# First feed-forward of a two-layer network: a second pair of PSUM banks for the gelu input, tiles computed four ahead, and the result added back one group at a time

## The chip, the core and the metric

The kernel runs on one core of one Trainium2 chip. The metric is the device time of one execution in microseconds (us), median of three runs. Engines are named as in the profile: PE is TensorE (matmul; PEld its weight loads), DVE is VectorE, ACT is ScalarE, POOL is GpSimd, SP issues most DMAs. PSUM has eight banks of 128 partitions x 512 float32.

## The reference, cut to what matters

```python
x = x + _L0_conv_ref(_ln_c(x), ...)            # window attention
t = t + _L0_ffn_ref(_ln_t(t), ...)             # the stage that is changed
x = x + _L1_conv_ref(_ln_c(x), ...)            # spectral convolution
t = t + _L1_ffn_ref(_ln_t(t), ...)             # top-2 experts, 682 wide
...
# _L0_ffn_ref: 2048 tokens of 64 values, 8 experts, hidden width 128
probs = softmax(xf @ gate_w + gate_b); cw = the two largest probs of each token, else 0
for each expert e:
    h = gelu(xf @ W1[e] + b1[e])
    out += cw[:, e] * (h @ W2[e] + b2[e])
```

The 2048 tokens are x (2 x 32 x 32 pixels of 64 channels). Each feed-forward and convolution is preceded by a normalization over the channels.

## The kernel before, in words

One program holds all four stages; each engine has its own list of instructions, written by hand, and waits on semaphores. The changed stage is `ffn0`, the first feed-forward. It is dense: all eight experts are computed for all tokens and multiplied by the gate.

The work of `ffn0` is 16 steps t. Step t = 8f + e handles half f of the tokens (1024 of them) and expert e. The 1024 tokens of a half stand as two halves r of 512, one on partitions 0 to 63, one on 64 to 127, so each step has two items it = 2t + r. A step is made of:

- `hidden(t)` on PE (L652): two 64-row float32 matmuls of 512 columns, item r into bank r (banks 0 and 1).
- gelu on ACT (L987): one activation for each item from its bank to an SBUF buffer `g32`, of which there are six (three steps). An item may overwrite a buffer only when the product of the item six before is made (`gm_rdy`). After the two items of a step ACT converts one staged piece of a later stage's weights from float32 to float16 (`expert_stage`, L972), which waits for that piece's DMA.
- `gate_rows(t)` on PE (L661): two float16 matmuls that spread the gate of expert e over 128 partitions, into banks 2 and 3.
- `gated` on DVE (L1356): for each item gelu times gate row, from `g32` and the bank into `gp` (four buffers).
- `outputs(t)` on PE (L675, with four bias matmuls L672 ahead of it where e = 0): the product times W2, added up in bank 4 (f = 0) or 5 (f = 1).

PE issues, for each t, `gate_rows(t)`, `hidden(t + 3)`, `outputs(t - 1)`. It is an in-order list: a wait at one of them holds those behind it. `hidden(t)` waits until the gelu of step t - 1 has read banks 0 and 1:

```python
if t >= 1:
    pe.wait_ge(g_rdy, 2 * t)
```

`gate_rows(t)` waits until DVE has multiplied step t - 1, since that frees banks 2 and 3. Ahead of the loop stand the router's matmuls (L642, into banks 6 and 7), `hidden(0)` to `hidden(2)`, and the transposes of the gates (L690, into bank 6), which wait for DVE's `cws_rdy` (its last operation is L1343).

When a half f is complete, DVE copies the sum from bank 4 + f to SBUF (`keep`, L1362), PE transposes it back in four transposes into bank 6 + f (`turn`, L681), and DVE adds it to x (`add`, L1367) and starts the next normalization for two groups of 256 columns (`centre`: a sum L1166 and a subtraction L1167 for each group). For f = 0 this stands after steps 9 and 10 of the loop, for f = 1 at its end. The convolution's normalization (L1173 on) needs all four groups centred.

Beside this, SP loads the weights of later stages: 16 pieces of 384 KB (`stage`, L391, four buffers) and, with pieces 4 to 11, eight blocks of 1024 KB (L381). Piece n is issued when POOL has subtracted in piece n - 4 (L1112), which follows ACT's conversion of that piece. After piece 15 POOL runs a memset (L1114) and four multiplications (L1118) for the convolution.

The work before `ffn0` (attention) and after it (convolution, second feed-forward) is not touched. After `ffn0` each stage needs the one before it.

Of the kernel before, what the change touches and what calls it, by code (L numbers as in the profile page):

```python
# [34 lines left out]
P = 128  # L35
# [15 lines left out]
def build(nc, inp, out):  # L51
    ctx = ExitStack()
    with ctx:
# [371 lines left out]
        def _(pe):  # L425
# [210 lines left out]
            def ffn0():  # L636
                pe.wait_ge(xs_hi, 2 * NG)
                pe.wait_ge(xs_lo, 2 * NG)
                for j in range(NT):
                    r = j % 2  # L640
                    rows = slice(64 * r, 64 * r + 64)
                    mm = pe.matmul(bank(7 - r)[:, 8 * (j // 2):8 * (j // 2) + 8], XT[rows, (j // 2) * P:(j // 2 + 1) * P],  # L642
                                   small[rows, 0:8], start=True, stop=True)
                mm.then_inc(lg_rdy, 1)

                def hidden(t):
                    f, e = divmod(t, 8)
                    if t >= 1:
                        pe.wait_ge(g_rdy, 2 * t)
                    for r in range(2):  # L650
                        rows = slice(64 * r, 64 * r + 64)
                        pe.matmul(bank(r), W1p[rows, e, :], XW(XT, f)[rows], start=True, stop=True).then_inc(h_rdy, 1)  # L652

                def gate_rows(t):
                    f, e = divmod(t, 8)
                    pe.wait_ge(spread_rdy, f + 1)
                    if t >= 1:
                        pe.wait_ge(gm_rdy, 2 * t)
                    for r in range(2):
                        rows = slice(64 * r, 64 * r + 64)  # L660
                        pe.matmul(bank(2 + r), sel[rows, e, :], spread[rows, f, :, :].rearrange("p j t -> p (j t)"),  # L661
                                  start=True, stop=True).then_inc(gb_rdy, 1)
# [24 lines left out]
                pe.wait_ge(cws_rdy, 2)  # L687
                pe.wait_ge(lg_read, 2)
                for f in range(2):
                    mm = pe.transpose(bank(6).bitcast(F16)[:, f * P:(f + 1) * P],  # L690
                                      cws[:, f, :, :, :, :].rearrange("p r s j e -> p (r s j e)"), ident[:])
# [12 lines left out]
                turn(1)  # L704
# [171 lines left out]
        def _(act):  # L876
# [103 lines left out]
            def ffn0_main():  # L980
                for t in range(16):
                    for it in (2 * t, 2 * t + 1):
                        e = t % 8
                        act.wait_ge(h_rdy, it + 1)
                        if it >= 6:
                            act.wait_ge(gm_rdy, it - 5)
                        act.activation(g32[it % 6], bank(it % 2), ACT.Gelu, bias=b1c[:, e:e + 1]).then_inc(g_rdy, 1)  # L987
                    expert_stage(t)

            def convolution():  # L990
# [158 lines left out]
        def _(dve):  # L1149
# [131 lines left out]
            def top_two(n, o):  # L1281
# [3 lines left out]
                if n == 0:  # L1285
                    for r in range(2):
                        dve.tensor_tensor(lg.rearrange("p (a r) e -> p a r e", r=2)[:, :, r, :],
                                          bank(7 - r)[:, 0:64].rearrange("p (a e) -> p a e", e=8),
                                          g0b.unsqueeze(1).broadcast_to([P, 8, 8]), ALU.add).then_inc(lg_read, 1)
                else:  # L1290
                    dve.tensor_copy(lg, o[:, 0:128].rearrange("p (j e) -> p j e", e=8)).then_inc(lg_read, 1)
# [42 lines left out]
            def ffn0():  # L1334
# [9 lines left out]
                dve.wait_ge(lanes, 2)  # L1344
                dve.wait_ge(ct_rdy, 1)
                for n in range(2):
                    row = bank(6).bitcast(F16)[:, n * P:(n + 1) * P].unsqueeze(1).broadcast_to([P, 4, P])
                    dve.tensor_tensor(spread[:, n, :, :], row, jmask[:].unsqueeze(2).broadcast_to([P, 4, P]),
                                      ALU.mult).then_inc(spread_rdy, 1)

                def gated(it):
                    dve.wait_ge(g_rdy, it + 1)
                    dve.wait_ge(gb_rdy, it + 1)
                    if it >= 4:
                        dve.wait_ge(y_used, it // 2 - 1)
                    dve.tensor_tensor(gp[it % 4], g32[it % 6], bank(2 + it % 2), ALU.mult).then_inc(gm_rdy, 1)  # L1356

                def keep(f):
                    dve.wait_ge(y_used, 8 * f + 8)
                    if f:  # L1360
                        dve.wait_ge(fin_rdy, f)
                    dve.tensor_copy(ysum, bank(4 + f)).then_inc(y_kept, 1)  # L1362

                def add(f):
                    cols = slice(8 * f, 8 * f + 8)
                    dve.wait_ge(fin_rdy, f + 1)
                    dve.tensor_tensor(X[:, cols, :], X[:, cols, :], bank(6 + f).rearrange("p (j c) -> p j c", c=C),  # L1367
                                      ALU.add).then_inc(x_rdy, 1)
                    dve.wait_ge(x_rdy, XD[1] + f + 1)
# [12 lines left out]
            def convolution():  # L1382
                norm(2, centred_before=NG)
# [265 lines left out]
```

## Time and profile before

| what | us |
|---|---|
| time, median of 3 runs | 426.8 (424.53 to 426.81) |
| profiled execution: first to last instruction (span) | 423.1 |
| median less span (launch and end, outside the span) | 3.7 |
| `ffn0`: first hidden matmul to the last `centre` | 131.86 to 192.36 |

The profiled execution has no time of its own on record beside its span; it is set against the median. Rows give a start time in the span, a duration in us, the engine and line, the operation, its tiles and how many instructions the row merges; in brackets stands the idle time of the engine just before and what ended it.

### The profile page before, as it was taken

The numbers are of one execution on the slowest core, as the hardware profiler recorded it, in microseconds if no ns is written. First come the engines' busy times: TensorE is split into PE (matmuls) and PEld (weight loads), VectorE is DVE, ScalarE is ACT, GpSimd is POOL, SyncE is SP. The second block draws the span as 40 slices with busy tenths as digits, with TensorE's granted clock in tenths as the row PEclk, the third lists the DMA queues.
The fourth block names the chain that finished last, engine by engine and source line by source line (L and its number), as shares of the span: only waits on it lengthen the run. The fifth ranks groups of instructions, "written<-read, shape, count | busy, mean of one in ns | idle before, by whom it ended". The sixth has DMA issues, their size and how long they took to land.

```text
span 423.1 us, 13743 instructions
## 1 busy us (share of the span) xinstructions
PE 301.0 (71%) x5349; PEld 202.8 (48%) x5349; DVE 283.7 (67%) x590; ACT 218.6 (52%) x426; POOL 169.6 (40%) x128
## 2 busy tenths in 40 slices
PE   0369979989647699762857804165999999999950
PEld 0356657455434122212757703133777777777740
DVE  2873955599985535759240397952888888887853
ACT  3646627667434577535552436000767676676740
POOL 5200082267210456499200040005366666666540
PEclk9999989999955599995559976555999999999985
DMA  4105649340034799400002502001011111111004
GB/s 148 46 4 121 139 149 193 114 152 5 5 115 159 273 398 412 159 2 0 2 2 66 220 0 99 0 0 32 25 35 36 39 33 37 33 39 32 32 14 152
DMA packets 31178, 37.20 MB, mean 88 GB/s; under 512 B 20964, under 2 KB 23524, under 8 KB 29716
## 3 DMA queue, kind: packets, MB, share of 16 engines
q1 hardware_dynamic: 28628, 32.55, 23.6%
q0 software_dynamic: 2496, 3.84, 3.0%
q8 instruction: 45, 0.74, 0.7%
q14 instruction: 9, 0.07, 0.1%
HBM read 29.33 MB, written 7.14 MB: 86 GB/s over the span
## 4 chain that ended last, share of the span: by engine, by line
PE 35%; DVE 12%; issue 4%; ACT 2%; DMA 2%; POOL 1%; SPq 1%; DVEq 0%; POOLq 0%; ACTq 0%
PE ps L836 16%; PE ps L848 5%; PE ps L747 2%; PE ps L804 2%; PE ps L760 2%; DVE arena L1167 1%; PE ps L849 1%; DVE arena L1186 1%; PE ps L821 1%; ACT arena L1004 1%; PE ps L438 1%; PE ps L731 1%; PE ps L780 1%; PE ps L722 1%; DVE arena L1449 1%
## 5 line engine op out<-in xcount | busy, mean ns | idle before, releaser
L836 PE MATMUL ps<-arena 128*128 128x128 f16 x936 | 74.6, 226 | 5.1 <-DVE arena L1505 2.8
L1043 ACT ACTIVATE arena<-ps 128x384 f32<-128x384 f32 x78 | 38.2, 490 | 66.4 <-PE ps L836 66.4
L836 PEld LDWEIGHTS ps<-arena 128*128 x936 | 54.5, 99 | 19.5 <-issue 12.4
L1132 POOL DMA_INDIRECT arena<-rows_x,arena x39 | 38.0, 973 | 52.8 <-DVE arena L1464 40.6
L1505 DVE TENSOR_TENSOR arena<-ps,arena 128x384 f32<-128x384 f32 x78 | 43.5, 558 | 20.1 <-ACT arena L1043 15.8
L1144 POOL DMA_INDIRECT parts<-arena x39 | 38.4, 984 | 35.2 <-DVE arena L1492 32.8
L1091 POOL TENSOR_TENSOR arena<-arena 128x1024 f32<-128x1024 f32 x8 | 23.1, 2910 | 55.9 <-DMA arena<-c_dram 55.9
L1488 DVE TENSOR_TENSOR arena<-arena 128x384 f16<-128x384 f32 x78 | 42.8, 549 | 0.1
L1112 POOL TENSOR_TENSOR arena<-arena 64x768 f16<-64x768 f32 x16 | 26.3, 1641 | 39.6 <-ACT arena L972 39.6
L848 PE MATMUL ps<-arena 128*128 x234 | 38.2, 228 | 2.0 <-DVE arena L1492 1.6
L1028 ACT CAST arena<-arena 128x384 f16<-128x384 f32 x78 | 39.2, 503 | 0.0
L438 PE MATMUL ps<-ident,arena 128*128 128x128 f16 x96 | 11.0, 308 | 37.9 <-DVE arena L1186 36.2
L849 PE MATMUL ps<-arena 128*128 x234 | 35.4, 193 | 0.0
L1356 DVE TENSOR_TENSOR arena<-arena,ps 128x512 f32<-128x512 f32 x32 | 20.6, 684 | 18.5 <-PE ps L661 17.9
L1257 DVE RECIPROCAL arena<-arena 128x512 f32<-128x512 f32 x8 | 26.7, 3344 | 4.8 <-ACT arena L944 4.8
L438 PEld LDWEIGHTS ps<-ident,arena 128*128 128x128 f16 x96 | 9.8, 144 | 39.1 <-DVE arena L1186 22.0
L848 PEld LDWEIGHTS ps<-arena 128*128 128x128 f16 x234 | 22.3, 96 | 11.2 <-issue 3.1
L987 ACT ACTIVATE arena<-ps,small 128x512 f32<-128x512 f32 x32 | 20.2, 683 | 13.5 <-PE ps L652 10.8
L652 PE MATMUL ps<-arena 64*128 64x512 f32 x64 | 22.5, 784 | 5.1 <-ACT arena L987 5.0
L849 PEld LDWEIGHTS ps<-arena 128*128 128x128 f16 x234 | 23.1, 99 | 0.0
L492 PE MATMUL ps<-arena 64*32 64x128 f32 x1024 | 20.4, 286 | 3.2 <-issue 1.9
L1122 POOL TENSOR_TENSOR arena<-arena 128x3072 f16<-128x3072 f32 x1 | 6.0, 6016 | 39.0 <-ACT arena L1019 39.0
(207 smaller groups left out, 623.9 us busy)
## 6 DMA issues: line engine op xcount, KB each, us to landing
arena<-in_wc SPq DMA_DIRECT2D x8, 1024.0 KB, 8.0
arena<-in_w SPq DMA_DIRECT2D x16, 384.0 KB, 5.6
c_dram<-arena SPq DMA_DIRECT2D x32, 128.0 KB, 2.8
arena<-c_dram SPq DMA_DIRECT2D x16, 256.0 KB, 4.6
arena<-in_w SPq DMA_DIRECT2D x1, 1536.0 KB, 8.6
arena<-in_numbers SPq DMA_DIRECT2D x1, 1024.0 KB, 9.6
rows_x<-arena SPq DMA_DIRECT2D x1, 1024.0 KB, 3.9
arena<-parts SPq DMA_DIRECT2D x8, 128.0 KB, 2.5
```

What stands on the lines that cost most here:

```text
L438: mm = pe.transpose(dst[:, j * P:(j + 1) * P], xrow[:, 4 * g + j, s, :], ident[:])
L836: mm = pe.matmul(bank(2 * w + half)[:, c * P:(c + 1) * P], wt.rearrange("p a n -> p (a n)"), xb[b % 2][:, i * P:(i + 1) * P], start=(i == ...
L848: pe.matmul(o[:, 0:2 * C], fh[n][:, cs], wt, start=(half == 0 and c == 0), stop=False)
L849: mm = pe.matmul(o[:, 0:C], fl[n][:, cs], wt[:, 0:C], start=False, stop=(half == 1 and c == 2))
L1028: act.copy(fh[2 * odd + half], f32[half]).then_inc(gg_hi, 1)
L1043: act.activation(s32[half], bank(half)[:, 0:HALF], ACT.Silu).then_inc(s_rdy, 1)
L1112: pool.tensor_tensor(half, stage[n % 4][64:P], half, ALU.subtract).then_inc(st_done, 1)
L1132: pool.indirect_dma_start(xg[b % 4], None, rows_x, bass.IndirectOffsetOnAxis(ap=row_i[:, b:b + 1], axis=0)).then_inc(gathered[b % 4], 16)
L1144: pool.indirect_dma_start(parts, bass.IndirectOffsetOnAxis(ap=dst_i[:, b:b + 1], axis=0), ys[b % 4], None).then_inc(added[b % 2], 16)
L1257: dve.reciprocal(rsc[cg % 2], rsc[cg % 2]).then_inc(scale_rdy, 1)
L1488: dve.tensor_tensor(fl[n], f32[half], fh[n], ALU.subtract).then_inc(gg_lo, 1)
L1505: dve.tensor_tensor(f32[half], bank(2 + half)[:, 0:HALF], s32[half], ALU.mult).then_inc(gg_rdy, 1)
```

## The change

Items alternate between two pairs of banks for the gelu input (`hbank`: banks 0 and 1 for even t, 6 and 7 for odd t), so `hidden(t)` waits for the gelu of step t - 2, and PE issues it four steps ahead (`hidden(t + 4)`; four ahead of the loop). The router's logits move to banks 3 and 2, the transposed gates to bank 5. Gate rows stay in banks 2 and 3, except steps 13 (banks 0 and 1) and 14 (banks 6 and 7), which wait for gelus in place of DVE's product; step 15 waits for the product of step 12. The turned sums go to bank 4 (their second half for f = 1 to bank 6), with a semaphore for each half. The add and the centring are done one group at a time: group 0 after step 10, group 1 after step 12, groups 2 and 3 at the end, and the last `keep` is done in two halves.

```diff
-        XD = {1: 2, 2: 2 + 2, 3: 2 + 2 + 2}
+        XD = {1: 2, 2: 2 + 4, 3: 2 + 4 + 2}
+        def hbank(it):
+            return bank(it % 2 + 6 * (it // 2 % 2))
+        def gbank(it):
+            return bank(it % 2 + {13: 0, 14: 6}.get(it // 2, 2))
...
                 def hidden(t):
-                    if t >= 1:
-                        pe.wait_ge(g_rdy, 2 * t)
+                    if t >= 2:
+                        pe.wait_ge(g_rdy, 2 * t - 2)
-                        pe.matmul(bank(r), W1p[rows, e, :], XW(XT, f)[rows], start=True, stop=True).then_inc(h_rdy, 1)
+                        pe.matmul(hbank(2 * t + r), W1p[rows, e, :], XW(XT, f)[rows], start=True, stop=True).then_inc(h_rdy, 1)
...
                 def gate_rows(t):
-                    if t >= 1:
-                        pe.wait_ge(gm_rdy, 2 * t)
+                    if t in (13, 14):
+                        pe.wait_ge(g_rdy, 2 * t + 4)
+                    elif t >= 1:
+                        pe.wait_ge(gm_rdy, 2 * (13 if t == 15 else t))
-                        pe.matmul(bank(2 + r), sel[rows, e, :], ...
+                        pe.matmul(gbank(2 * t + r), sel[rows, e, :], ...
...
                 def turn(f):
                     pe.wait_ge(y_kept, f + 1)
                     for j in range(4):
-                        mm = pe.transpose(bank(6 + f)[:, j * P:(j + 1) * P], ysum[:, j * P:(j + 1) * P], identF[:])
-                    mm.then_inc(fin_rdy, 1)
+                        if f and j == 2:
+                            pe.wait_ge(y_kept, 3)
+                        o = bank(6 if f and j >= 2 else 4)
+                        mm = pe.transpose(o[:, j * P:(j + 1) * P], ysum[:, j * P:(j + 1) * P], identF[:])
+                        if j % 2:
+                            mm.then_inc(fin_rdy, 1)
...
-                for t in range(3):
+                for t in range(4):
                     hidden(t)
                 pe.wait_ge(cws_rdy, 2)
-                pe.wait_ge(lg_read, 2)
...
-                    if t + 3 < 16:
-                        hidden(t + 3)
+                    if t + 4 < 16:
+                        hidden(t + 4)
...
                 def keep(f):
                     dve.wait_ge(y_used, 8 * f + 8)
-                    if f:
-                        dve.wait_ge(fin_rdy, f)
-                    dve.tensor_copy(ysum, bank(4 + f)).then_inc(y_kept, 1)
+                    for half in range(1 + f):
+                        cols = slice(256 * half, 256 * half + 512 // (1 + f))
+                        dve.tensor_copy(ysum[:, cols], bank(4 + f)[:, cols]).then_inc(y_kept, 1)
-                def add(f):
-                    cols = slice(8 * f, 8 * f + 8)
+                def add(g):
+                    cols = slice(4 * g, 4 * g + 4)
...
-                    centre(2, (2 * f, 2 * f + 1))
+                    centre(2, (g,))
...
                     if t == 9:
                         keep(0)
-                    if t == 10:
-                        add(0)
+                    if t in (10, 12):
+                        add(t // 2 - 5)
                 keep(1)
-                add(1)
+                add(2)
+                add(3)
```

On PE the opening of `ffn0` reads, before (L652 is `hidden`, L690 the transposes of the gates, L661 `gate_rows`):

```order
L652 MATMUL ps<-arena 128x512 [waits ld_f0]
L652 MATMUL ps<-arena 128x512
L652 MATMUL ps<-arena 128x512 [waits g_ready]
L652 MATMUL ps<-arena 128x512
L652 MATMUL ps<-arena 128x512 [waits g_ready]
L652 MATMUL ps<-arena 128x512
L690 MATMUL ps<-ident,arena 128x128 [waits logits_read,gates_split]
```

and now (L660 is `hidden`, L704 the transposes):

```order
L660 MATMUL ps<-arena 128x512 [waits ld_f0]
L660 MATMUL ps<-arena 128x512 x3
L660 MATMUL ps<-arena 128x512 [waits g_ready]
L660 MATMUL ps<-arena 128x512
L660 MATMUL ps<-arena 128x512 [waits g_ready]
L660 MATMUL ps<-arena 128x512
L704 MATMUL ps<-ident,arena 128x128 [waits gates_split]
```

Two steps instead of one are issued without a wait for a gelu, and four steps instead of three stand ahead of the transposes.

On DVE the end of the loop reads, before (L1356 is `gated`, L1362 `keep`, L1367 `add`, L1166 and L1167 `centre`):

```order
L1356 TENSOR_TENSOR arena<-arena,ps 128x512 [waits y_used,gate_rows_ready,g_ready] x2
L1367 TENSOR_TENSOR arena<-arena,ps 128x512 [waits y_turned]
L1166 TENSOR_REDUCE mu<-arena 128x4 [waits x_ready]
L1167 SCALAR_TENSOR_TENSOR arena<-mu,arena 128x256 [waits vec_step]
L1166 TENSOR_REDUCE mu<-arena 128x4
L1167 SCALAR_TENSOR_TENSOR arena<-mu,arena 128x256 [waits vec_step]
L1356 TENSOR_TENSOR arena<-arena,ps 128x512 [waits y_used,gate_rows_ready,g_ready] x10
L1362 COPY arena<-ps 128x512 [waits y_turned,y_used]
```

and now (L1370 `gated`, L1376 `keep`, L1381 `add`, L1180 and L1181 `centre`):

```order
L1370 TENSOR_TENSOR arena<-arena,ps 128x512 [waits y_used,gate_rows_ready,g_ready] x2
L1381 TENSOR_TENSOR arena<-arena,ps 128x256 [waits y_turned]
L1180 TENSOR_REDUCE mu<-arena 128x4 [waits x_ready]
L1181 SCALAR_TENSOR_TENSOR arena<-mu,arena 128x256 [waits vec_step]
L1370 TENSOR_TENSOR arena<-arena,ps 128x512 [waits y_used,gate_rows_ready,g_ready] x4
L1381 TENSOR_TENSOR arena<-arena,ps 128x256 [waits y_turned]
L1180 TENSOR_REDUCE mu<-arena 128x4 [waits x_ready]
L1181 SCALAR_TENSOR_TENSOR arena<-mu,arena 128x256 [waits vec_step]
L1370 TENSOR_TENSOR arena<-arena,ps 128x512 [waits y_used,gate_rows_ready,g_ready] x6
L1376 COPY arena<-ps 128x256 [waits y_used]
L1376 COPY arena<-ps 128x256
```

Group 1 now stands four products later than group 0, with six products behind it instead of ten. ACT, POOL and SP keep their lists; only the banks that gelu reads change.

## Rows read from the trace of the kernel before

**Rows 1.** Page of the profile: span, and granted TensorE clock in 40 slices

```profile
span 423.1 us, 13743 instructions
...
PEclk9999989999955599995559976555999999999985
```

**Rows 2.** Waits, 128 to 193 us: in total, times, longest

```profile
PEld ps L652 <- ACT arena L987: 11.4, 12, 3.7
ACT arena L987 <- PE ps L652: 10.8, 12, 1.6
```

**Rows 3.** Timeline, one of the steps in the middle of the loop

```profile
156.98 1.26 ACT L987 ACTIVATE arena<-ps,small 128x512 f32<-128x512 f32 x2 [0.49 <-PE ps L652]
157.89 0.39 PE L661 MATMUL ps<-arena 64*128 64x512 f16 x2
158.13 0.83 ACT L972 CAST arena<-arena 128x768 f16<-128x768 f32 x1
158.30 1.13 PE L652 MATMUL ps<-arena 64*128 64x512 f32 x4
158.37 1.28 DVE L1356 TENSOR_TENSOR arena<-arena,ps 128x512 f32<-128x512 f32 x2 [1.19 <-PE ps L661]
159.36 1.08 PE L675 MATMUL ps<-arena 128*64 128x512 f32 x4
159.46 1.26 ACT L987 ACTIVATE arena<-ps,small 128x512 f32<-128x512 f32 x2 [0.49 <-PE ps L652]
```

**Rows 4.** Timeline of PE, the step whose hidden matmuls waited for nothing

```profile
171.41 0.39 PE L661 MATMUL ps<-arena 64*128 64x512 f16 x2
171.64 1.02 PE L652 MATMUL ps<-arena 64*128 64x512 f32 x4
172.59 1.08 PE L675 MATMUL ps<-arena 128*64 128x512 f32 x4
173.60 0.39 PE L661 MATMUL ps<-arena 64*128 64x512 f16 x2
```

**Rows 5.** Timeline, the opening of the stage

```profile
131.86 2.08 PE L652 MATMUL ps<-arena 64*128 64x512 f32 x4
136.05 2.08 PE L652 MATMUL ps<-arena 64*128 64x512 f32 x4 [2.11 <-ACT arena L987]
139.53 0.23 DVE L1343 TENSOR_TENSOR arena<-arena 128x64 f16<-128x64 f32 x1
141.49 0.40 PE L690 MATMUL ps<-ident,arena 128*128 128x128 f16 x2
142.83 0.61 PE L661 MATMUL ps<-arena 64*128 64x512 f16 x2 [0.95 <-DVE arena L1348]
```

**Rows 6.** Timeline, the add and centring inside the loop

```profile
173.10 0.68 DVE L1367 TENSOR_TENSOR arena<-arena,ps 128x512 f32<-128x512 f32 x1
175.06 1.64 POOL L1112 TENSOR_TENSOR arena<-arena 64x768 f16<-64x768 f32 x1 [0.25 <-ACT arena L972]
175.46 1.52 DVE L1167 SCALAR_TENSOR_TENSOR arena<-mu,arena 128x256 f32<-128x256 f32 x1
176.91 1.27 DVE L1356 TENSOR_TENSOR arena<-arena,ps 128x512 f32<-128x512 f32 x2
```

**Rows 7.** SP's issues of pieces 4 and 12; landing times of L391; DMA in the loop

```profile
138.45 0.33 SPq L391 DMA_DIRECT2D arena<-in_w  x1
163.19 8.54 SPq L391 DMA_DIRECT2D arena<-in_w  x4
DMA to landing us min/median/max: 3.2/5.6/9.1
156.00:160.00 4.00, 3.98 (x18) 0.91 (x17) 2.46 (x4) 3.01 (x5) 2.60 (x2) 1.00 1.04 417
```

**Rows 8.** Timeline, the end of the stage

```profile
187.83 0.69 DVE L1362 COPY arena<-ps 128x512 f32<-128x512 f32 x1 [1.18 <-PE ps L675]
191.24 1.12 DVE L1167 SCALAR_TENSOR_TENSOR arena<-mu,arena 128x256 f32<-128x256 f32 x1
```

More of the change, by code:

```diff
@@ L641, in ffn0 @@
                     rows = slice(64 * r, 64 * r + 64)
-                    mm = pe.matmul(bank(7 - r)[:, 8 * (j // 2):8 * (j // 2) + 8], XT[rows, (j // 2) * P:(j // 2 + 1) * P],
+                    mm = pe.matmul(bank(3 - r)[:, 8 * (j // 2):8 * (j // 2) + 8], XT[rows, (j // 2) * P:(j // 2 + 1) * P],
                                    small[rows, 0:8], start=True, stop=True)
@@ L656, in gate_rows @@
                     pe.wait_ge(spread_rdy, f + 1)
-                    if t >= 1:
-                        pe.wait_ge(gm_rdy, 2 * t)
+                    if t in (13, 14):
+                        pe.wait_ge(g_rdy, 2 * t + 4)
+                    elif t >= 1:
+                        pe.wait_ge(gm_rdy, 2 * (13 if t == 15 else t))
                     for r in range(2):
                         rows = slice(64 * r, 64 * r + 64)
-                        pe.matmul(bank(2 + r), sel[rows, e, :], spread[rows, f, :, :].rearrange("p j t -> p (j t)"),
+                        pe.matmul(gbank(2 * t + r), sel[rows, e, :], spread[rows, f, :, :].rearrange("p j t -> p (j t)"),
                                   start=True, stop=True).then_inc(gb_rdy, 1)
@@ L680, in turn @@
                     for j in range(4):
-                        mm = pe.transpose(bank(6 + f)[:, j * P:(j + 1) * P], ysum[:, j * P:(j + 1) * P], identF[:])
-                    mm.then_inc(fin_rdy, 1)
+                        if f and j == 2:
[4 more added lines that the diff above has]
+                            mm.then_inc(fin_rdy, 1)
                 pe.wait_ge(ld_f0, LD_F0)
-                for t in range(3):
+                for t in range(4):
                     hidden(t)
                 pe.wait_ge(cws_rdy, 2)
-                pe.wait_ge(lg_read, 2)
                 for f in range(2):
-                    mm = pe.transpose(bank(6).bitcast(F16)[:, f * P:(f + 1) * P],
+                    mm = pe.transpose(bank(5).bitcast(F16)[:, f * P:(f + 1) * P],
                                       cws[:, f, :, :, :, :].rearrange("p r s j e -> p (r s j e)"), ident[:])
@@ L986, in ffn0_main @@
                             act.wait_ge(gm_rdy, it - 5)
-                        act.activation(g32[it % 6], bank(it % 2), ACT.Gelu, bias=b1c[:, e:e + 1]).then_inc(g_rdy, 1)
+                        act.activation(g32[it % 6], hbank(it), ACT.Gelu, bias=b1c[:, e:e + 1]).then_inc(g_rdy, 1)
                     expert_stage(t)
@@ L1287, in top_two @@
                         dve.tensor_tensor(lg.rearrange("p (a r) e -> p a r e", r=2)[:, :, r, :],
-                                          bank(7 - r)[:, 0:64].rearrange("p (a e) -> p a e", e=8),
+                                          bank(3 - r)[:, 0:64].rearrange("p (a e) -> p a e", e=8),
                                           g0b.unsqueeze(1).broadcast_to([P, 8, 8]), ALU.add).then_inc(lg_read, 1)
@@ L1346, in ffn0 @@
                 for n in range(2):
-                    row = bank(6).bitcast(F16)[:, n * P:(n + 1) * P].unsqueeze(1).broadcast_to([P, 4, P])
+                    row = bank(5).bitcast(F16)[:, n * P:(n + 1) * P].unsqueeze(1).broadcast_to([P, 4, P])
                     dve.tensor_tensor(spread[:, n, :, :], row, jmask[:].unsqueeze(2).broadcast_to([P, 4, P]),
@@ L1355, in gated @@
                         dve.wait_ge(y_used, it // 2 - 1)
-                    dve.tensor_tensor(gp[it % 4], g32[it % 6], bank(2 + it % 2), ALU.mult).then_inc(gm_rdy, 1)
+                    dve.tensor_tensor(gp[it % 4], g32[it % 6], gbank(it), ALU.mult).then_inc(gm_rdy, 1)
                 def keep(f):
                     dve.wait_ge(y_used, 8 * f + 8)
-                    if f:
-                        dve.wait_ge(fin_rdy, f)
-                    dve.tensor_copy(ysum, bank(4 + f)).then_inc(y_kept, 1)
-                def add(f):
-                    cols = slice(8 * f, 8 * f + 8)
-                    dve.wait_ge(fin_rdy, f + 1)
-                    dve.tensor_tensor(X[:, cols, :], X[:, cols, :], bank(6 + f).rearrange("p (j c) -> p j c", c=C),
+                    for half in range(1 + f):
[3 more added lines that the diff above has]
+                    cols = slice(4 * g, 4 * g + 4)
+                    dve.wait_ge(fin_rdy, g + 1)
+                    dve.tensor_tensor(X[:, cols, :], X[:, cols, :],
+                                      bank(6 if g == 3 else 4)[:, g % 2 * 256:g % 2 * 256 + 256].rearrange("p (j c) -> p j c", c=C),
                                       ALU.add).then_inc(x_rdy, 1)
-                    dve.wait_ge(x_rdy, XD[1] + f + 1)
-                    centre(2, (2 * f, 2 * f + 1))
+                    dve.wait_ge(x_rdy, XD[1] + g + 1)
+                    centre(2, (g,))
                 for t in range(16):
```

## The prediction

> **What bounds the kernel now.** I read the page first for the span and the clock, then the waits of the stage, then single steps in the timeline, then the DMA. The span is 423.1 us; the engine clock row shows PE at half speed from about 116 to 148 us and again after 190, and at full speed in between [rows 1]. The stage runs from 131.86 to 192.36 us [rows 5, 8].
>
> The two largest waits between PE and ACT are one ring: PE's hidden matmuls wait 11.4 us for gelu and gelu waits 10.8 us for the hidden matmuls [rows 2]. One step shows it. Gelu runs 156.98 to 158.24, the hidden matmuls of a later step start at 158.30 and last 1.13 to 159.43, gelu starts again at 159.46: 0.06 + 1.13 + 0.03 + 1.26 = 2.48 us, and 159.46 - 156.98 is 2.48 [rows 3]. ACT idles 0.49 of it, DVE 1.19. PE has no visible gap, but its hidden matmuls start 0.41 after the gate rows (157.89 to 158.30) where they waited and 0.23 after them (171.41 to 171.64) in a step where they did not; without the wait a step takes 173.60 - 171.41 = 2.19 us [rows 4]. So the ring costs 0.29 us a step over what PE itself needs. That is the first thing to see: the gain to be had in the middle of the loop is small, although the waits add up to 22 us.
>
> **Part 1, the opening.** PE's hidden matmuls of step 1 start at 136.05 after 2.11 us of waiting for the first gelu [rows 5]. The gates are split at 139.53 + 0.23 = 139.76, but their transposes start at 141.49, behind the hidden matmuls of step 2 [rows 5]. Now steps 0 and 1 need no wait, so four steps of 2.08 end at 131.86 + 8.32 = 140.2 (steps 2 and 3 wait for gelus that end about when PE arrives), and the transposes start at about 140.1: 1.4 us earlier. The gate rows of step 0 follow 1.34 later, as before, at 141.4 in place of 142.83. If hidden matmuls ran faster, 139.76 would be the bound and the gain 1.7; if the second gelu comes late it is 0.5 less. I take 1.4. The moved banks of logits and transposes and the dropped wait for the logits cost nothing: those were long read.
>
> **Part 2, the loop to step 9.** PE alone would allow 2.19. A longer ring remains: ACT may overwrite a `g32` buffer only when the product three steps back is made. From a gate row's start DVE starts 0.48 later (157.89 to 158.37), its first item takes 0.65, gelu of three steps on takes 1.26 + 0.06, then 0.06 to the hidden matmuls of two steps after that, which stand behind the next gate row, and 1.06 + 1.01 of PE to the gate row after it [rows 3, 4]. That is 2.5 + 2.07 = 4.6 for two steps, 2.30 a step. Against 2.48 this gives 0.18 for each of seven steps, 1.3; I take 1.0, for seven even steps are more than a loop with a conversion, biases and DMA waits in it keeps. With part 1, and nothing for steps 1 and 2 at half clock, the gate rows of step 9 come at 167.8 - 2.4 = 165.4.
>
> **Part 3, the end of the loop.** Two paths lead to the gate rows of step 12, the first by the DMA. ACT converts piece 12 ahead of the gelu of step 13, and the hidden matmuls of step 15 need that gelu. Piece 12 is issued at 163.19 and lands 9.1 later, at 172.3 [rows 7]. It stands in a full queue: the DMA moves 417 GB/s at a share of 1.04 [rows 7]. Faster steps issue pieces sooner but do not widen the DMA. Piece 4 lands at 138.45 + 3.2 = 141.65 [rows 7]; eight pairs of 1.44 MB (384 + 1024 KB) at 417 GB/s take 27.7 us more, so piece 12 can't land before 169.3. Before, it took 3 us longer, as the queue was not full in the first steps; with pieces 5 to 8 issued one to three us sooner it fills. I take 170.2; the ends are 169.3 and 172.3.
>
> From there: conversion 0.8 (171.0), gelu 1.28 (172.3), hidden 1.06, outputs 1.01, gate rows of step 12 at 174.4. The other path: gate rows of step 9 at 165.4, products and `keep` to 168.0, turn, gate rows of step 10 at 169.1, products to 170.9, add and centring of group 0 to 172.8, products of step 11 to 174.1, gate rows at 174.2. They meet, so neither alone decides.
>
> From 174.4: DVE's products of step 12, 0.49 + 1.29 (176.2); add and centring of group 1, 1.9 (178.1); products of steps 13 to 15 without a wait for PE, since their gate rows have their own banks, 3.8 (181.9); last outputs 1.15, `keep` at 183.1. Before it was at 187.83 [rows 8], so 4.7 is gained. In it is the old hole: DVE was held by an add and two centrings from 173.10 to 176.91, 3.81 us [rows 6]. The same work is now two holes of 1.9, the first partly under PE's work.
>
> The price of a hole is the uncertain term. Add 0.42, sum 0.42, subtraction 0.42 at best, makes 1.3; the subtraction at 175.46 took 1.52, and POOL's subtraction ran 175.06 to 176.70 beside it, so the hole can be 2.4 [rows 6]. I take 1.9. The Trainium skill (SBUF — State Buffer, "SBUF: two separate sides") says that VectorE with two SBUF inputs and GpSimd take a shared pair of ports exclusively for a whole instruction. The trace agrees: 1.52 is 1.24 until POOL's end plus about 0.3 to 0.4. By that rule alone a subtraction could wait up to POOL's 1.64, and both holes would be at worst 2.9.
>
> **Part 4, after the last output.** From 187.83 to 192.36, 4.53 us: copy, four transposes, add, and two centrings, of which the last subtraction took 1.12 [rows 8] in place of 0.42. In halves: copy 0.42, two transposes 0.45, then DVE runs add, sum, subtraction twice, six times 0.44: 3.5 us, or 4.2 with the same slow subtraction. POOL's work moves earlier with ACT's, so I take 4.2: the end at 187.3 in place of 192.36. 0.3 of gain here; ends 0 and 1.0.
>
> **The sum.** 4.7 + 0.3 is 5.0, or 5.1 unrounded (192.36 - 187.3). All of it lies before the convolution, whose loads have landed by then (the last pieces are issued from 163.19 to 171.73 [rows 7]), so the rest of the program shifts by the same amount: span 418.0. The median stands 3.7 above the span, so 421.7 us, against 426.8. The runs before spread over 2.3 us, and about 1% (4.3 us) is what a measurement of this kernel can tell from no change: the forecast is just beyond it.
>
> **The rivals.**
>
> 1. *The DMA keeps its times.* Piece 12 lands at 172.3 again, and ACT is held there: everything after moves 2.1 later than in my sum, gain 3.0, 423.8 us. For it: 417 GB/s at a share of one [rows 7]. Against it: the first steps issue sooner. The Trainium skill (DMA: Bandwidth & Descriptors, "Specifications") gives about 358 GB/s as the limit of HBM for a core; the trace shows 417, so the measurement decides. By 358 piece 12 would land at about 173.9, and this rival would hold with 425.4.
>
> 2. *It does less than it says: the loop keeps 2.48.* If gelu is paced by the `g32` ring in a worse phase than I reckon, only the opening gains, gate rows of step 9 at 166.4, and DVE's path to step 12 is 1.0 late: gain 4.1, 422.7 us.
>
> 3. *The clock.* PE now has no gaps in its first four steps, where it had 2.11 us before step 1 [rows 5]. If the clock rises to full speed several us before 150, the steps at half clock (2.08 for hidden matmuls where 1.13 is possible) shrink, and DVE's path gains up to 3. But the DMA bound holds at 169.3, which leaves 0.9 more: gain 6.0, and 6.7 with the cheap holes: 420.5.
>
> 4. *Slower.* The same clock the other way. PE's work comes in thicker pieces with a wait for the transposes and the first products between them (about 1 us at 140.6 and again before step 5's hidden matmuls). If the clock then stays at 1.2 GHz into the loop, a step costs 0.4 + 1.8 + 1.7 = 3.9 instead of 2.3: 1.6 a step, so from four such steps on the change loses. With six it is 9.6 - 5.1 = 4.5 slower, 431.3 us. Against it: the clock rose at 150 in the middle of the same dense work, and PE is now at least as busy.
>
> **How the numbers follow.** Forecast 0.56, rival 1 0.19, rival 2 0.13, rival 3 0.08, rival 4 0.04. The forecast's own spread is about 1.3 (the holes 1.3 to 2.4, landing 169.3 to 172.3, the next clock rise in the convolution). Faster by over 1% needs 422.5 or less: 0.7 of the forecast (0.39), 0.5 of rival 2 (0.06), all of rival 3 (0.08), a tenth of rival 1 (0.02): 0.55. Slower by over 1% is rival 4 in its full size, 0.03. The rest, 0.42, is within 1%. The range goes from 419.3 (rival 3 and 1.2 of spread) to 425.4 (rival 1 with its worst holes).
>
> **What would show it.** Right, if in the new trace the transposes of the gates start near 140.1; the steps in the middle of the loop take 2.2 to 2.35, with PE hardly waiting for gelu; the conversion of piece 12 waits for its DMA until 169.5 to 171; products of steps 13 to 15 follow each other at 1.3; `keep` starts near 183 and the last subtraction ends near 187.3. Wrong, if steps stay at 2.48, if piece 12 lands after 172, if the clock rises elsewhere than near 150, or if the stages after 192 us change their own length.

## The result, and the profile after

The changed kernel took 420.49 us (median of 4 runs, 420.0 to 423.81) against 426.74 before: ratio 0.9886, 95% interval 0.9836 to 0.9935, so 1.1% faster. The forecast was 421.7, range 419.3 to 425.4. Its span is 418.7 us:

```profile
span 418.7 us, 13744 instructions
...
PEclk9999989999955699895559955555999999999985
```

Each run of the changed kernel lies 2.1 us above its span (420.82 for this one), where I had set 3.7 between the span and the median before: the profiled execution before was about 1.6 us quicker than its median.

Spans of two executions are not enough here. The first hidden matmul starts at 130.22 where it started at 131.86 [rows 5], in code that no edit touches, and in the profiles below it starts anywhere from 130.2 to 134.3; what follows the stage takes 228.1 to 231.9. I therefore compare the stage alone: from the first hidden matmul to the end of the last centring subtraction, 60.5 us before [rows 5, 8] and 58.3 in the changed kernel. Only 2.2 of the 4.4 us between the spans were made in the stage; 1.6 lie ahead of it and 0.5 behind it.

**The opening.** The timeline of the changed kernel (L1355 and L1357 split the gates, L704 transposes them, L672 is `gate_rows`):

```profile
135.52 1.42 DVE L1332 TENSOR_TENSOR arena<-arena,sm 128x128 f32<-128x128 f32 x1
...
137.04 1.72 POOL L1126 TENSOR_TENSOR arena<-arena 64x768 f16<-64x768 f32 x1 [0.25 <-ACT arena L986]
137.30 1.52 DVE L1355 CAST arena<-arena 128x64 f16<-128x64 f32 x1
138.93 1.64 POOL L1126 TENSOR_TENSOR arena<-arena 64x768 f16<-64x768 f32 x1 [0.16 <-ACT arena L986]
139.00 1.63 DVE L1355 CAST arena<-arena 128x64 f16<-128x64 f32 x1
140.94 0.40 PE L704 MATMUL ps<-ident,arena 128*128 128x128 f16 x2 [3.52 <-DVE arena L1357]
142.28 0.61 PE L672 MATMUL ps<-arena 64*128 64x512 f16 x2 [0.94 <-DVE arena L1362]
```

The transposes come 10.7 us after the first hidden matmul, before 9.6 [rows 5]: 1.1 later, not 1.4 earlier. Two casts of 128 x 64 elements take 1.52 and 1.63 us, each until a POOL subtraction that runs beside it ends. In the kernel before, the same two casts were short:

```profile
138.94 0.20 DVE L1341 CAST arena<-arena 128x64 f16<-128x64 f32 x1
...
139.31 0.18 DVE L1341 CAST arena<-arena 128x64 f16<-128x64 f32 x1
```

The operation at L1332 is long too (it takes 0.29 us where POOL is idle), but it was as long before (L1318 there, 1.41 us at 137.16, beside POOL's subtraction in piece 0), so it is no part of the difference.

**The middle** (L672 `gate_rows`, L660 `hidden`, L1001 gelu):

```profile
148.16 0.39 PE L672 MATMUL ps<-arena 64*128 64x512 f16 x2
150.35 0.39 PE L672 MATMUL ps<-arena 64*128 64x512 f16 x2
150.76 1.13 PE L660 MATMUL ps<-arena 64*128 64x512 f32 x4
151.62 1.28 ACT L1001 ACTIVATE arena<-ps,small 128x512 f32<-128x512 f32 x2 [0.19 <-DVE arena L1370]
152.83 0.39 PE L672 MATMUL ps<-arena 64*128 64x512 f16 x2
153.06 1.02 PE L660 MATMUL ps<-arena 64*128 64x512 f32 x4
155.02 0.39 PE L672 MATMUL ps<-arena 64*128 64x512 f16 x2
```

Steps alternate between 2.19 (148.16 to 150.35) and 2.48 (150.35 to 152.83): in every second one the hidden matmuls wait for gelu (0.41 us after the gate rows in place of 0.23), and a gelu waits 0.19 us for DVE's product, which is what frees its `g32` buffer: the longer ring of the prediction. From step 2 to 9 it is 16.2 us, 2.32 a step (forecast 2.30).

**The end of the loop.** The waits of the stage, then the timeline (L986 conversion, L399 issue of a piece, L686 `outputs`, L1370 `gated`):

```profile
ACT arena L1001 <- DVE arena L1370: 7.8, 5, 4.9
ACT arena L986 <- DMA arena<-in_w: 4.8, 3, 2.1
```

```profile
160.04 9.77 SPq L399 DMA_DIRECT2D arena<-in_w  x4
...
166.91 0.83 ACT L986 CAST arena<-arena 128x768 f16<-128x768 f32 x1 [1.48 <-DMA arena<-in_w]
...
171.01 0.83 ACT L986 CAST arena<-arena 128x768 f16<-128x768 f32 x1 [2.10 <-DMA arena<-in_w]
...
171.28 0.42 DVE L1181 SCALAR_TENSOR_TENSOR arena<-mu,arena 128x256 f32<-128x256 f32 x1
...
173.06 1.84 PE L660 MATMUL ps<-arena 64*128 64x512 f32 x4 [1.64 <-ACT arena L1001]
...
174.84 1.98 PE L686 MATMUL ps<-arena 128*64 128x512 f32 x4
...
177.22 1.28 DVE L1370 TENSOR_TENSOR arena<-arena,ps 128x512 f32<-128x512 f32 x2 [4.33 <-PE ps L672]
```

Piece 12 is issued 29.8 us after the first hidden matmul (before 31.3) and converted 40.8 after it (before, landing at 40.4 [rows 5, 7]): 1.5 us sooner into the queue, not sooner out of it. The DMA itself was not behind. From 4 to 38 us after the start it moved 353 GB/s, or 12.0 MB, where it had moved 345 GB/s, or 11.7 MB, before (first line changed, second before; the columns are told below):

```profile
134.22:168.22 34.00, 28.41 (x115) 7.64 (x116) 21.10 (x34) 23.27 (x36) 18.55 (x12) 0.88 0.90 353
...
135.86:169.86 34.00, 30.49 (x112) 7.75 (x112) 18.02 (x34) 23.01 (x36) 18.19 (x12) 0.79 0.89 345
```

The eight pairs and piece 12 are 11.9 MB. As many bytes as that had moved by 38 us, yet piece 12 came 2.8 us later. Then PE's matmuls take 1.84 and 1.98 where 1.13 and 1.08 are usual. The windows show why (columns: us; busy time of PE, PEld, DVE, ACT and POOL; granted clock as a share of 2.4 GHz; DMA share; GB/s):

```profile
172.00:173.00 1.00, 0.00 (x0) 0.00 (x0) 0.90 (x2) 1.00 (x3) 1.00 (x1) 1.00 0.10 40
173.00:174.00 1.00, 0.94 (x4) 0.30 (x4) 0.00 (x0) 1.00 (x3) 0.75 (x2) 0.67 0.02 9
174.00:175.00 1.00, 1.00 (x6) 0.16 (x4) 0.00 (x0) 1.00 (x3) 1.00 (x1) 0.50 0.00 0
```

PE idles through 172 to 173, held by ACT, held by the DMA, and the clock falls to 1.2 GHz. DVE idles 4.33 us. The gate rows of step 12 come 46.5 us after the start, as before.

**The tail:** from there the products of steps 13 and 14 follow each other without a wait, that of step 15 waits 0.35 us for PE, and the end is shorter:

```profile
179.67 2.48 DVE L1370 TENSOR_TENSOR arena<-arena,ps 128x512 f32<-128x512 f32 x4
182.50 1.28 DVE L1370 TENSOR_TENSOR arena<-arena,ps 128x512 f32<-128x512 f32 x2 [0.35 <-PE ps L672]
...
184.97 0.76 DVE L1376 COPY arena<-ps 128x256 f32<-128x256 f32 x2 [1.18 <-PE ps L686]
...
188.07 0.42 DVE L1181 SCALAR_TENSOR_TENSOR arena<-mu,arena 128x256 f32<-128x256 f32 x1
```

From `keep` to the last subtraction 3.5 us, before 4.5 [rows 8].

### The profile page after: what moved, and what is told of

Its sections match the earlier page's. It is cut to its first block, busy times and chain, and to the rows that moved or that the text cites. A ratio compares the mean times of both kernels' runs of the same rounds, so it can differ in the third digit from the quotient of the medians.

```text
span 418.7 us, 13744 instructions
## 1 busy us (share of the span) xinstructions
PE 300.4 (72%) x5349; PEld 202.9 (48%) x5349; DVE 283.9 (68%) x593; ACT 218.5 (52%) x426; POOL 169.8 (41%) x128
## 4 chain that ended last, share of the span: by engine, by line
PE 59%; DVE 20%; issue 7%; DMA 5%; ACT 5%; SPq 3%; POOL 1%; DVEq 0%; POOLq 0%; ACTq 0%
PE ps L850 16%; PE ps L862 5%; PE ps L500 5%; PE ps L468 3%; DMA arena<-in_w 3%; PE ps L761 2%; PE ps L686 2%; PE ps L818 2%; PE ps L581 2%; PE ps L774 2%; PE ps L541 2%; DVE arena L1200 2%; PE ps L594 2%; DVE arena L1271 2%; PE ps L613 2%
## 5 line engine op out<-in xcount | busy, mean ns | idle before, releaser
L1057 ACT ACTIVATE arena<-ps 128x384 f32<-128x384 f32 x78 | 38.3, 491 | 66.7 <-PE ps L850 66.7
L850 PEld LDWEIGHTS ps<-arena 128*128 x936 | 54.8, 99 | 19.5 <-issue 12.6
L862 PE MATMUL ps<-arena 128*128 x234 | 38.1, 227 | 2.0 <-DVE arena L1508 1.6
L446 PE MATMUL ps<-ident,arena 128*128 128x128 f16 x96 | 10.9, 305 | 36.1 <-DVE arena L1200 35.0
L1370 DVE TENSOR_TENSOR arena<-arena,ps 128x512 f32<-128x512 f32 x32 | 20.5, 684 | 17.7 <-PE ps L672 15.9
L1001 ACT ACTIVATE arena<-ps,small 128x512 f32<-128x512 f32 x32 | 20.4, 689 | 10.5 <-DVE arena L1370 7.8
L660 PE MATMUL ps<-arena 64*128 64x512 f32 x64 | 21.8, 771 | 3.0 <-ACT arena L1001 2.8
```

The costliest lines, as they stand in the source:

```text
L850: mm = pe.matmul(bank(2 * w + half)[:, c * P:(c + 1) * P], wt.rearrange("p a n -> p (a n)"), xb[b % 2][:, i * P:(i + 1) * P], start=(i == ...
L862: pe.matmul(o[:, 0:2 * C], fh[n][:, cs], wt, start=(half == 0 and c == 0), stop=False)
L1057: act.activation(s32[half], bank(half)[:, 0:HALF], ACT.Silu).then_inc(s_rdy, 1)
```

## The experiments

Times named "after the start" count from the first hidden matmul of the same profile; "stage" is as above. Runs of the kernel before lay between 423.7 and 430.6 us, so ratios tell kernels apart by a per cent or so; the length of the stage in a trace shows smaller things, in one execution each. The two profiles of the changed kernel differ by 2.4 us of stage, so a smaller difference between two kernels counts only where the rows show its cause.

The theories: A, the shared DMA queue holds ACT and with it PE at the end of the loop, against B, the ring or the adds set the end; C, POOL's earlier subtractions hold DVE's split of the gates; D, the start of the stage and the fall of the clock are chance.

| kernel | stage | transposes | gate rows 2 | gate rows 12 | last keep | ratio (95%) |
|---|---|---|---|---|---|---|
| before | 60.5 | 9.6 | 18.9 | 46.5 | 56.0 | 1 |
| changed | 58.3 | 10.7 | 17.9 | 46.5 | 54.8 | 0.989 (0.984 to 0.994) |
| changed, again | 55.9 | 10.7 | 17.4 | 44.1 | 52.3 | one run, 419.16 us |
| late blocks | 54.7 | 10.7 | 18.4 | 42.9 | 51.1 | 0.981 (0.972 to 0.990) |
| before, late blocks | 60.2 | 9.6 | 18.9 | 46.2 | 55.7 | 0.999 (0.995 to 1.003) |
| POOL waits for the split | 55.3 | 8.0 | 14.4 | 43.2 | 51.8 | 0.982 (0.975 to 0.990) |
| both | 49.9 | 7.2 | 13.6 | 38.1 | 46.3 | 0.972 (0.964 to 0.980) |
| one pair | 56.6 | 9.6 | 18.9 | 44.5 | 53.1 | 0.988 (0.981 to 0.994) |
| adds whole | 59.8 | 10.7 | 18.9 | 47.8 | 56.3 | 0.990 (0.987 to 0.994) |
| gate rows in 2 and 3 | 57.5 | 10.7 | 18.0 | 44.1 | 53.6 | 0.988 (0.981 to 0.995) |
| both, one pair | 57.1 | 9.6 | 19.5 | 45.3 | 53.6 | 0.985 (0.981 to 0.989) |
| before, both | 62.0 | 9.6 | 19.5 | 46.9 | 57.7 | 1.000 (0.997 to 1.003) |
| both, group 1 after 11 | 49.0 | 7.2 | 13.6 | 38.1 | 45.4 | 0.971 (0.966 to 0.976) |

**Late blocks.** The eight 1024 KB blocks are not needed before the convolution; here they follow the last piece.

```diff
-                if 4 <= n < 12:
-                    load_weights(n - 4)
+                if n == 15:
+                    for m in range(8):
+                        load_weights(m)
```

> The changed kernel, but the eight 1024 KB blocks are issued after piece 15 and not with pieces 4 to 11. Theory A (the shared DMA queue holds ACT and with it PE): pieces land within 5 us of their issue, ACT no longer waits for pieces 10 to 12 (4.8 us of waits go to 0), PE keeps 2.4 GHz to the end of the loop, the gate rows of step 12 come 42.5 to 43.5 us after the first hidden matmul in place of 46.5, the last keep near 51 in place of 54.8, and the whole is 3 to 4.5 us faster than the changed kernel (ratio to the kernel before about 0.980). Theory B (the ring of ACT, DVE and PE or the adds set the end, DMA waits are only their shadow): within 1 us of the changed kernel. The blocks land at the latest about 22 us after piece 15, before the convolution wants them; if they don't, its matmuls wait and the gain is less.

The stage is 54.7 (3.6 and 1.2 less than the two profiles of the changed kernel) and the gate rows of step 12 come at 42.9 after the start. Pieces land in 3.3 us (median; 6.6 in the changed kernel), and no wait of ACT for them is left in the trace, where it had been 4.8 us:

```profile
DMA to landing us min/median/max: 3.0/3.3/6.8
```

The blocks are in by about 194 us, before they are wanted. Theory A holds for the wait; its worth is known only as the 1.2 to 3.6 us of stage, and the ratios of the whole (0.981 and 0.989) have intervals that overlap.

**The same on the kernel before.**

> The kernel before with the same late issue of the eight blocks. Theory A: in the kernel before only 2.1 us of ACT's time went to these waits, and most of it lay beside DVE's long add, so it gains at most 1 us (ratio 0.998 to 1.0). Theory B: the same. If it gains 3 us or more, the DMA and not the pair of banks was the larger limit before the change too.

Stage 60.2, ratio 0.999: before the change the DMA was all but hidden. It became a bound through the change.

**POOL waits for the split of the gates.** One wait for `cws_rdy` ahead of the subtraction of piece 1:

```diff
                 pool.wait_ge(st_hi, n + 1)
+                if n == 1:
+                    pool.wait_ge(cws_rdy, 2)
```

> The changed kernel, but POOL's subtraction in piece 1 waits until DVE has split the gates. Theory C (DVE's two small casts of the split, 1.5 and 1.6 us in the changed kernel and 0.2 before, are held by POOL's subtractions of pieces 1 and 2, which now run earlier): the casts take 0.2 us again, the transposes of the gates start 8 us after the first hidden matmul in place of 10.7, the gate rows of step 0 about 2.7 earlier. The end moves little, 0 to 1 us faster, since the landing of piece 12 is tied to the DMA. Rival (the casts are slow for another reason, such as the clock or ACT's traffic): they stay at 1.5 us and nothing moves.

```profile
141.29 0.20 DVE L1357 CAST arena<-arena 128x64 f16<-128x64 f32 x1
141.52 0.22 DVE L1359 TENSOR_TENSOR arena<-arena 128x64 f16<-128x64 f32 x1
141.67 0.19 DVE L1357 CAST arena<-arena 128x64 f16<-128x64 f32 x1
...
142.17 0.28 PE L704 MATMUL ps<-ident,arena 128*128 128x128 f16 x2 [0.75 <-DVE arena L1359]
142.26 3.24 POOL L1128 TENSOR_TENSOR arena<-arena 64x768 f16<-64x768 f32 x2 [1.47 <-DVE arena L1359]
```

The casts take 0.2 us again and the transposes start 2.8 us sooner, as theory C says. The gate rows of step 2 gain 3.5, not 2.8: the transposes take 0.28 and the next gate rows 0.39 where they took 0.40 and 0.61, as the clock is still up. The stage is 55.3, below both profiles of the changed kernel, by 3.0 and 0.6. The DMA now holds ACT for 7.2 us in five waits. PE idles 1.63 us behind one of them, the clock is down from 32 to 35 us after the start, and the gate rows of steps 8 and 9 come 4.7 us apart. Piece 12 is converted at 39.0, 1.8 and 1.0 sooner than in the changed kernel.

**Both edits together**, with the wait ahead of piece 0:

> Late blocks, and POOL's subtraction in piece 0 and all later ones waits for the split of the gates. Theories A and C together: the gains add, since without the DMA wait an earlier opening reaches the end: 5 to 7.5 us faster than the changed kernel (ratio to the kernel before about 0.973). If the end is bound by something else (DVE's 32 products and adds, or the ring), it is equal to the late blocks alone.

Stage 49.9, 6.0 to 8.4 less than the changed kernel. The gains add to more than their sum in the changed kernel's better profile (1.2 + 0.6): each alone leaves the other bound. Part of the surplus is that the wait stands ahead of piece 0 here: the operation at L1332 (L1335 in this kernel) takes 0.29 us in place of 1.42, and the transposes and the gate rows of step 2 come 0.8 sooner than with the wait ahead of piece 1.

**The changed kernel once more.**

> The changed kernel once more, for one more profile. In the first one the stage took 58.3 us from the first hidden matmul to the last subtraction (60.5 before), and 1.6 us of the 4.4 by which the spans differ lay ahead of the stage, in code that no edit touches. Theory D (the start of the stage is chance, and so is the drop of PE's clock to 1.2 GHz at 173.7 us): the start lies anywhere in 130 to 134 us again, and if the clock doesn't drop near the gate rows of step 12 the stage takes 56 to 57. Rival (the change moves the start by way of code placement): it starts at 130.2 within 0.3. The opening is the same in both: transposes 10.7 us after the first hidden matmul, pieces 10 to 12 waited for.

It starts at 132.93, so theory D holds for the start. The clock stays up at step 15, with PE held 1.01 us instead of 1.64:

```profile
172.93 0.83 ACT L986 CAST arena<-arena 128x768 f16<-128x768 f32 x1 [1.47 <-DMA arena<-in_w]
...
174.97 1.13 PE L660 MATMUL ps<-arena 64*128 64x512 f32 x4 [1.01 <-ACT arena L1001]
...
176.03 1.08 PE L686 MATMUL ps<-arena 128*64 128x512 f32 x4
```

Piece 12 is converted 40.0 after the start. Its 0.8 and the clock, (1.84 - 1.13) + (1.98 - 1.08) = 1.6, are the 2.4 us between the two profiles.

**One pair of banks' worth of lead**: hidden matmuls three ahead, each waiting for the step before.

```diff
-                    if t >= 2:
-                        pe.wait_ge(g_rdy, 2 * t - 2)
+                    if t >= 1:
+                        pe.wait_ge(g_rdy, 2 * t)
...
-                for t in range(4):
+                for t in range(3):
...
-                    if t + 4 < 16:
-                        hidden(t + 4)
+                    if t + 3 < 16:
+                        hidden(t + 3)
```

> The changed kernel, but PE issues the hidden matmuls three steps ahead and each waits for the gelu of the step before, as before the change; the rest of the change stays (gate rows of steps 13 and 14 in other banks, group by group adds). If the second pair of banks is what pays, a step takes 2.48 us again and the stage 60 us, no faster than before. If the adds and the freed gate rows pay, the stage takes 57 to 58.5, near the changed kernel. POOL's subtractions then run later and the casts of the split take 0.2 us each, transposes at 9.6.

The loop is the old one to the hundredth (gate rows of step 9 at 35.9), and the stage is still 56.6: 3.9 less than before. So the adds by group and the freed gate rows bring most of what the change brings, and the second pair 0.8 in one profile of the changed kernel and less than nothing (-1.6) in the other. The ratios say the same: 0.988 without the second pair's lead, 0.989 with it.

**Adds whole**, both groups after step 10:

```diff
-                    if t in (10, 12):
-                        add(t // 2 - 5)
+                    if t == 10:
+                        add(0)
+                        add(1)
```

> The changed kernel with groups 0 and 1 both added and centred after step 10, as one hole of about 2.6 to 3.8 us. I expect it within 1 us of the changed kernel: DVE idles 4.3 us ahead of the products of step 12 there, so the hole after step 10 is covered by the wait for piece 12, and the hole of 1.3 us after step 12, which stands on the path to the end, goes. It may be faster by up to 1.3 us. If splitting the adds was what pays, it is 1 to 2 us slower.

```profile
174.82 1.87 DVE L1181 SCALAR_TENSOR_TENSOR arena<-mu,arena 128x256 f32<-128x256 f32 x1
...
176.66 1.64 POOL L1126 TENSOR_TENSOR arena<-arena 64x768 f16<-64x768 f32 x1 [0.25 <-ACT arena L986]
...
177.51 1.07 DVE L1181 SCALAR_TENSOR_TENSOR arena<-mu,arena 128x256 f32<-128x256 f32 x1
...
178.50 1.27 DVE L1370 TENSOR_TENSOR arena<-arena,ps 128x512 f32<-128x512 f32 x2
...
179.92 0.39 PE L672 MATMUL ps<-arena 64*128 64x512 f16 x2 [1.87 <-DVE arena L1370]
```

My expectation missed: the stage is 59.8, 1.6 to 4.0 slower. The two subtractions each meet a POOL subtraction (1.87 and 1.07 in place of 0.42), the hole is 4.6 us long (173.92 to 178.50), and PE's gate rows of step 12 wait for it, not for the DMA. Part of the gap is chance: the overlaps depend on where POOL stands, piece 12 was converted 41.8 after the start in this execution (40.8 and 40.0 in the changed kernel), and the clock was down from 48 to 52 us.

**Gate rows all in banks 2 and 3:**

```diff
-            return bank(it % 2 + {13: 0, 14: 6}.get(it // 2, 2))
+            return bank(it % 2 + 2)
...
-                    if t in (13, 14):
-                        pe.wait_ge(g_rdy, 2 * t + 4)
-                    elif t >= 1:
-                        pe.wait_ge(gm_rdy, 2 * (13 if t == 15 else t))
+                    if t >= 1:
+                        pe.wait_ge(gm_rdy, 2 * t)
```

> The changed kernel with all gate rows in banks 2 and 3, each waiting for DVE's product of the step before. In the tail a product pair then comes each 1.9 us in place of 1.3 (the kernel before shows 49.2, 51.1, 53.0 for the gate rows of steps 13 to 15): three times 0.6 later, 1.5 to 2 us slower than the changed kernel. If ACT's last gelus set the tail instead, nothing moves.

```profile
182.35 0.39 PE L669 MATMUL ps<-arena 64*128 64x512 f16 x2 [1.40 <-DVE arena L1367]
...
184.25 0.39 PE L669 MATMUL ps<-arena 64*128 64x512 f16 x2 [0.50 <-DVE arena L1367]
```

Gate rows come 1.90 apart again. The gate rows of step 12 stand at 44.1 in this run and in the changed kernel's second one; the last `keep` comes at 53.6 against 52.3: 1.3, and the stage 1.7. Not all of it is the banks: the subtractions of group 1 and of the last group took 0.79 and 0.81 us beside POOL in place of 0.42.

**Both edits with three steps ahead.**

> Late blocks, subtractions waiting for the split, and the rest of the change, but hidden matmuls three ahead with one step's wait, as before the change. The stage took 49.9 us with the second pair of banks and these two edits. If the second pair pays once the DMA and POOL are out of the way, this one takes 2.48 us a step instead of 2.34 (7 steps: 1.0 us) and its opening has the old order (transposes 9.6 after the first hidden matmul in place of 7.15, and one fewer step ahead): 53.5 to 54.5. If the pair pays nothing, 50 to 51.

Stage 57.1 against 49.9: once the DMA and POOL are out of the way the second pair is worth 7.2 us, more than I expected. 5.9 of it is there at the gate rows of step 2 (19.5 against 13.6). 2.5 stand at the transposes already (9.6 against 7.2), which follow a third step of hidden matmuls that waited for gelu; the clock tells of the rest. The page's clock row of the kernel with both edits:

```profile
PEclk9999989999985899995579966555999999999985
```

and of this one:

```profile
PEclk9999999999975589995579875555999999999995
```

Of the slices 12, 13 and 14, counted from 0 (some 125 to 157 us), the first row has 5, 8, 9 and the second 5, 5, 8. In windows of one us the clock rises 3 to 6 us after the start in each profile with four steps ahead, and 18 to 20 us after it in each with three. With POOL held back it stays up past the split, since PE has no long wait there (in the kernel with POOL's wait alone until 32 us, when the DMA holds ACT).

**Both edits on the kernel before.**

> The kernel before with the same two edits (late blocks, subtractions waiting for the split). Its transposes wait for PE's hidden matmuls and not for DVE, so I expect nothing of the second edit and 0.3 us of the first: stage 60.2, ratio 0.998 to 1.0. If the two edits alone gave what they gave on the changed kernel (8.4 and 6 us of stage), it would be near 52 to 54.

Ratio 1.000: neither edit is worth anything without the change. The stage (62.0) is 1.5 longer, with the clock up 1 us later than before and down once more between steps 12 and 13, which are 4.1 apart in place of 2.8.

**Group 1 after step 11**, on top of both edits:

```diff
-                    if t in (10, 12):
-                        add(t // 2 - 5)
+                    if t in (10, 11):
+                        add(t - 10)
```

> Late blocks, subtractions waiting for the split, and group 1 added after step 11 instead of 12. After step 12 DVE is the bound (products of steps 13 to 15 back to back) and the hole of 1.28 us stands on its path; between steps 10 and 12 it idles about 1.0 us a step. Moved there, it delays the gate rows of step 12 by 0.3 to 0.8 and frees 1.28 later: stage 49 to 49.5, 0.4 to 0.9 us faster than with group 1 after step 12. Rival: the second hole so close to the first delays PE by the whole of it, and it is the same or slower.

Stage 49.0, the gate rows of step 12 unmoved at 38.1. The whole kernel took 413.08 us against 425.89 (ratio 0.971), the shortest of all, and 2.9% below the kernel before; over the one with group 1 after step 12 the 0.9 us of stage is all that is shown.

## Why the prediction was right or wrong, point by point

- **The time and its sign** came out (421.7 forecast, 420.5 measured), but the stage gained 2.2 and 4.6 us in two profiles where the sum had 5.1. Three steps of it missed, and that the total came out is in part luck. For the profiled run (420.82) the stage gave 2.9 less than the sum; against that stand 1.6 from a start that came earlier, 0.5 from a shorter rest, and 1.6 because launch and end took 2.1 and not the 3.7 of the sum.
- **Part 1, opening, 1.4 us earlier: wrong.** The step that failed is the bound 139.76 for the split of the gates, taken as fixed. ACT's conversions of pieces 1 and 2 move ahead with their gelus (conversions at 5.9 and 7.8 after the start, before 7.5 and 10.9), POOL's subtractions follow, and meet DVE's casts. I had priced this collision for the centring alone. It costs 2.8 us: with POOL held back the transposes came 8.0 after the start, where the sum had 8.2, and 7.9 if the split alone bound them. The Trainium skill's rule of the shared ports (SBUF — State Buffer, "SBUF: two separate sides") names, beside VectorE instructions with two SBUF inputs, those in a two-port mode. No row shows the mode of the casts; that they end with POOL's instruction to 0.1 us agrees with the rule.
- **Part 2, 2.30 a step: right,** 2.32. The gate rows of step 9 came at 34.2 and 33.7 after the start where the sum had 33.5, though by another way: the opening lost 1.1 and the clock, up at 15 to 16 us after the start and not at 18, gave it back.
- **Part 3, piece 12 at 170.2: wrong,** and rival 1 true. After the start that is 38.3; it came at 40.8 and 40.0, before 40.4. The queue did fill sooner, as I said (12.0 MB by 38 us after the start, before 11.7), and as many bytes as the eight pairs and piece 12 hold (11.9 MB) had moved by then. The step that failed is the next one, that a piece lands as soon as the bytes ahead of it have moved: piece 12 came 2 to 3 us later, while the DMA's share was already falling (0.85 in the 2 us from 38, 0.73 in the next two). Late blocks remove the wait. With POOL held back, where 12.4 MB had moved by 38 us, piece 12 came at 39.0, so the landing is not fixed either.
- **The holes: too dear.** 1.9 each was forecast, 1.25 measured (170.37 to 171.62), since no POOL subtraction lay beside them: 1.3 us better than the sum in both. In other runs one did: the first hole is 2.2 us in the kernel where POOL waits and 2.7 with all gate rows in banks 2 and 3, above the 2.4 that ended my range. The value is chance.
- **The tail: right** but for the 0.35 us that step 15 waits for PE: from the gate rows of step 12 to `keep` 8.2 us, where the sum had 8.7 and the kernel before 9.5. With all gate rows in banks 2 and 3 it is 1.3 longer, 0.4 of that in a slow subtraction.
- **Part 4:** 4.2 taken, 3.5 measured, the cheap end.
- **The clock.** I named two rivals by it and both happened inside one execution: it rose within 6 us of the start, fell while PE waited for the split (137.4 to 140.9), rose again, and fell at 173.7. Neither reached the size of its rival. A pause of PE alone does not decide it. Before the change PE paused 1.87 us here, and the clock stayed at 2.4 GHz to 59 us after the start:

```profile
178.33 0.39 PE L661 MATMUL ps<-arena 64*128 64x512 f16 x2 [1.87 <-DVE arena L1356]
```

- **Rival 2** as put, a loop that stays at 2.48, did not happen. But what I credited to the lead was not its work: the adds and the gate rows brought 3.9 of at most 4.6, and the lead 0.8 at best.
- **Two prices** do not add up as written: rival 3's gains of 6.0 and 6.7 are 420.8 and 420.1 us, not 420.5, and rival 1 with holes of 2.4 ends at 424.8, not 425.4.

What stays open: why piece 12 lands 2 to 3 us after as many bytes have moved (pieces 13 and 14 are in flight by then, and no row separates them), why the clock fell after one pause and not after a longer one, and why the code ahead of the stage differs by 4 us from one execution to the next.

## What to carry to other kernels

When an engine is made to run ahead, follow everything that its list issues: here a later DMA queue and a POOL instruction beside two tiny casts took back nearly all that the lead gave, and two small edits that were worth nothing before it (ratio 1.000) were worth 6 us of stage or more after it. Loads that nobody waits for yet should stand behind those that hold an engine now. And compare a stage by its own length before crediting a span.

## What the runs showed of the hardware that I had not expected

- A 128 x 64 cast on DVE took 1.5 to 1.6 us beside a POOL subtraction and 0.2 alone, so a very small instruction can be the longest wait of a chain.
- Issued 1.5 us sooner into a full queue, a 384 KB load took 10.9 us instead of 9.1; with nothing large ahead of it the median was 3.3.
- How PE's first matmuls of a stage are issued moved its clock by some 15 us: it rose to 2.4 GHz 3 to 6 us after the start in the eight profiles with four steps issued ahead and 18 to 20 us after it in the five with three. Where PE then waited for the split it fell again for 3 to 7 us. At the loop's end one pause of 1.6 us was followed by a fall to 1.2 GHz that cost 1.6 us; one of 1.0 in another execution was not, nor was one of 1.87 in the kernel before.
